# Building more lane masks on VectorE, splitting the main weights later, and comparing ranks instead of keys

## The chip, the cores and the metric

The kernel runs on one core of a Trainium2 chip. The metric is the device time of one execution in microseconds. Before the change three runs gave 727.18, 727.04 and 724.49 us, median 727.04.

The core's engines run independently and meet through semaphores: PE (TensorE, matrix products into PSUM), DVE (VectorE), ACT (ScalarE), POOL (GpSimd) and SP (SyncE, which here only issues DMAs). Each engine works through its own queue strictly in order.

## The reference

The operation is one layer of a graph network with 50,000 nodes, 256 features, 12,500 edges and 8 relations, all in 32-bit floats:

```
hx   = einsum('ni,rio->rno', x, weight)          # only rows (edge_type, src) are used
msg  = hx[edge_type, src]
agg  = segment_sum(msg, dst, 50000)              # dst is sorted
y    = x + agg * sqrt(0.5) + bias + (x @ loop_weight) * sqrt(0.5)
out  = (y - mean(y)) / sqrt(var(y) + 1e-5)       # per row
```

## The kernel before

Nodes are processed as 98 blocks of 512 rows, each block as two "pairs" of 128-row tiles. For every pair PE turns x (L1157), ACT copies the turned rows (L1013), and PE multiplies with the main weight `w_main` (L1189), which is the loop weight times sqrt(0.5) plus the identity, with its row means taken out, so that the product already has mean zero. To keep 32-bit accuracy at the fast rate, w is split into `w_high` and `w_low`, x likewise (DVE, L789), and three products are added. The first 18 pairs ("held", or raw pairs) are different: they are multiplied unsplit with `w_main`, stored unnormalised, and loaded again later for the normalisation, because the list of nodes with edges isn't known yet.

**Start-up.** Two lists must be made from the 12,500 edges, laid out as 128 partitions by 98 columns, in 14 groups of 7 columns:
- *Sort groups* order the edges by relation into 105 message tiles. DVE builds 0/1 masks for a group in three instructions (`build_sort`: L756, L758, L761), and PE adds them up (L1229). DVE may build group k only when PE has done sort group k-2. When all 14 are done, DVE makes the lists (L771 to L778), and POOL gathers x rows by them.
- *Flag groups* mark which rows receive an edge. ACT builds columns (L1018), and for each of the 98 edge columns a lane mask of 128x128 16-bit elements is made: those of groups 0 to 3 by DVE (`build_lanes`, L730), those of groups 4 to 13, 70 masks, by POOL (L602), in column order. PE multiplies the two (L1223) and waits for a group's seven masks at its first product.

`startup` writes the common order of PE and ACT: in iteration k PE does sort group k-2, then a flag group, then the raw pairs of the iteration (from k = 1 one pair, number k + 3). Flag group k stands in iteration k up to group 10; groups 11, 12 and 13 stand in iterations 12, 14 and 16. ACT follows one pair behind PE. DVE's order is: prepare `w_main`, `w_high`, `w_low` (L699 to L718), a scan over the edges (L720), lane groups 0 and 1, positions, then sort group 0, lane group 2, sort group 1, lane group 3, and sort groups 2 to 13. PE's first product waits for `w_ready` = 2, which is the end of L718.

**After start-up.** An order written out by `schedule` fixes "slots" for PE: slot 18 is the first pair multiplied in split form; slot 22 the first message pair (gathered x rows times a relation's weights). Before slot 22 DVE must have split the relation weights (`split_low`, L783). Between slots 18 and 22 DVE works off: `low` of pairs 18 and 19, the offset list (L901 to L904), the flags (L906 to L909), then `low`, statistics and `split_low` in turn. POOL gathers the message rows (L566) and scatters the messages to DRAM in edge order (L573).

**Fix stage.** From about 420 us, 99 fix tiles are mixed in. A fix tile is a window of 127 consecutive edges plus the one before. DVE compares the node number of each row with that of each column (`same_keys`, L838) and PE multiplies the 0/1 matrix with the 128 messages (L1214), which gives every row the sum of its node's messages. The node numbers along the columns come from a small DRAM table, `key_table`, one row per window, which SP loads broadcast to all partitions, eight windows at a time (L478), into `keys`; the ones along the rows (`row_key`) are turned on PE (L1265) at slot 24, between the steps of `prepare_lists` (DVE, L870 on). POOL gathers the raw rows to be corrected (L590) and scatters the finished ones (L595).

Of the kernel before, what the change touches and what calls it, by code (L numbers as in the profile page):

```python
# [35 lines left out]
POOL_LANES = 4  # L36
# [29 lines left out]
def gnn_layernorm_kernel(nc, x, src, dst, rel, weight, bias, loop_weight, out):  # L66
# [71 lines left out]
    key_table = nc.dram_tensor("key_table", (FTP, P), F32).ap()  # L138
    padded_dst = nc.dram_tensor("padded_dst", (KEYS,), I32).ap()

    with ExitStack() as ctx:
# [20 lines left out]
        keys = sb("keys", [P, 2, UNIT, P], F32)  # L162
# [11 lines left out]
        row_key = sb("row_key", [P, FTP], F32)  # L174
        w_offset = sb("w_offset", [1, MTP], I32)
# [27 lines left out]
        lane_of = keys[:, :, :, :].rearrange("p a b d -> p (a b d)")[:, 0:GROUP * P].bitcast(F16).rearrange("p (c l) -> p c l", l=P)  # L203
# [39 lines left out]
        key_row = placed[:, 0:P]  # L243
# [35 lines left out]
        w_ready = sem("w_ready")  # L279
        scale_made = sem("scale_made")  # L280
# [28 lines left out]
        keys_loaded = [sem(f"keys_loaded{i}") for i in range(2)]  # L309
        key_rows_ready = sem("key_rows_ready")  # L310
        key_table_out = sem("key_table_out")
# [18 lines left out]
        own_keys_loaded = sem("own_keys_loaded")  # L330
# [77 lines left out]
        def startup(step_f, step_s, step_m, late):  # L408

            for k in range(-1, GROUPS + 4):  # L410
                if 2 <= k < GROUPS + 2:
                    step_s(k - 2)
                for group in range(GROUPS):
                    if k == group + max(0, group - 10):
                        step_f(group)
                for m in raw_pairs(k - late):
                    step_m(m)
# [13 lines left out]
        def _(sp):  # L431
# [44 lines left out]
            def load_keys(u):  # L476
                size = min(UNIT, FTP - u * UNIT)
                sp.dma_start(keys[:, u % 2, 0:size, :].rearrange("p t k -> p (t k)"),  # L478
                             key_table[u * UNIT:u * UNIT + size, :].rearrange("t k -> (t k)").partition_broadcast(P)).then_inc(keys_loaded[u % 2], 16)
# [4 lines left out]
            for s in range(len(slots) + STORE_LATE):  # L484
                kind, n, fs = at_slot(s)
                if kind == "m" and n % 2 and n // 2 + BLOCK_RING < BLOCKS:
                    sp.wait_ge(turned, s + 1)
                    load_block(n // 2 + BLOCK_RING)
                if s < HOLD + 5 and s >= 5 and s % 2:
                    store_block((s - 5) // 2)  # L490
                if s - STORE_LATE in block_end and s - STORE_LATE >= HOLD:
                    store_block(block_end[s - STORE_LATE])
                if s == HOLD + 2:
                    sp.wait_ge(flag_grouped, GROUPS)
                    sp.wait_ge(group_sorted, GROUPS)
                    sp.dma_start(key_i[0:FTP, :], windows).then_inc(keys_in, 16)
                    sp.dma_start(next_i[0:FTP, :], after).then_inc(keys_in, 16)
                if s == LISTS_AT + 4:
                    sp.wait_ge(key_rows_ready, 1)
                    sp.dma_start(key_table, key_row[0:FTP, :]).then_inc(key_table_out, 16)  # L500
                if s == LISTS_AT + 10:
                    sp.wait_ge(key_table_out, 16)
                    for u in range(2):
                        load_keys(u)
                if s - 7 in late_at:
                    store_late(late_at[s - 7])
                if s + 4 in late_at:
                    load_late(late_at[s + 4])
                if s == WINDOWS_AT:
                    for j in range(MPAIRS - OUT_RING, MPAIRS):  # L510
                        sp.wait_ge(scattered[j % OUT_RING], scatters_done(j))
                    for i in range(6):
                        load_window(i)
                for f in fs:
                    if f + 6 < FT:
                        wait(sp, f_product, f - 1)
                        load_window(f + 6)
                    if f % UNIT == UNIT - 1 and f // UNIT + 2 < UNITS:
                        sp.wait_ge(same_built, f + 1)
                        load_keys(f // UNIT + 2)  # L520
# [6 lines left out]
            with sp.If(needs_repair(sp)):  # L527
                sp.wait_ge(repair_open, 1)
                with sp.Fori(0, FTP) as i:
                    sp.wait_ge(own_keys_used, i + 1)  # L530
                    past(sp, sp_past)
                    sp.dma_start(own_keys, padded_dst[bass.ds(i * RUN, P)].partition_broadcast(P)).then_inc(own_keys_loaded, 16)
# [124 lines left out]
        def _(dve):  # L657
# [21 lines left out]

            dve.wait_ge(rel_in, 32)  # L680
# [153 lines left out]
            def same_keys(i):  # L834
                if i % UNIT == 0:
                    dve.wait_ge(keys_loaded[(i // UNIT) % 2], 16 * (i // UNIT // 2 + 1))
                wait(dve, f_product, i - WINDOW_RING + 1)
                nc.vector.tensor_scalar(same[:, i % WINDOW_RING, :], keys[:, (i // UNIT) % 2, i % UNIT, :], row_key[:, i:i + 1], None, ALU.is_equal).then_inc(same_built, 1)  # L838
# [31 lines left out]
            def prepare_lists(k):  # L870
                if k == 0:
                    dve.wait_ge(keys_in, 32)
                    nc.vector.tensor_copy(key_f[0:FTP, :], key_i[0:FTP, :])
                    link(nc.vector.tensor_copy(next_f[0:FTP, :], next_i[0:FTP, :]))
                    link(nc.vector.tensor_tensor(key_eq[0:FTP, :], key_f[0:FTP, :], next_f[0:FTP, :], ALU.is_equal))
                    link(nc.vector.scalar_tensor_tensor(out=key_at[0:FTP, :], in0=key_eq[0:FTP, :], scalar=float(SKIP), in1=key_f[0:FTP, :], op0=ALU.mult, op1=ALU.add))
                    nc.vector.memset(key_at[0:FTP, 0:1], float(SKIP)).then_inc(keys_ready, 1)
                    link(nc.vector.tensor_copy(key_row[0:FTP, :], key_f[0:FTP, :]))
                    nc.vector.tensor_copy(key_row[0:FTP, 0:1], key_f[0:FTP, RUN:P]).then_inc(key_rows_ready, 1)
# [11 lines left out]
                if k == 3:  # L891
                    dve.wait_ge(keys_turned, 1)
                    link(nc.vector.tensor_scalar(disorder[:, :], misc_ps[:, 384:385], 0.5, float(SKIP), ALU.is_gt, ALU.mult))
                    nc.vector.tensor_copy(repair_flag[:, :], disorder[0:1, :]).then_inc(flag_ready, 1)
                    nc.vector.tensor_copy(row_key[:, :], misc_ps[:, 128:128 + FTP]).then_inc(fix_lists_ready, 1)
# [17 lines left out]
            for s in range(HOLD, len(slots) + 6):  # L913
# [21 lines left out]
                if s == f_at[0] - 3:  # L935
                    for i in range(3):
                        same_keys(i)
                for f in fs:
                    if f + 3 < FT:
                        same_keys(f + 3)  # L940
# [10 lines left out]
            with dve.If(needs_repair(dve)):  # L951
# [7 lines left out]
                with dve.Fori(0, FTP) as i:  # L959
# [8 lines left out]
                    dve.wait_ge(own_keys_loaded, 16 * i + 16)  # L968
# [169 lines left out]
        def _(pe):  # L1138
# [93 lines left out]
            def first_pair(q):  # L1232
                if q == 0:
                    pe.wait_ge(w_ready, 2)
# [77 lines left out]
```

## Time and profile before

| | |
|---|---|
| profiled execution | 727.0 us |
| its span | 725.0 us |
| median of three runs | 727.04 us (724.49 to 727.18) |
| mean granted PE clock | 0.955 |
| PE busy | 88% of the span |
| DVE busy | 77% |
| POOL busy | 71% |
| ACT busy | 66% |
| DMA | 182.68 MB, mean 252 GB/s |

The busy shares are averages over stages with different limits. The start-up ends at about 115 us; the message stage lasts to about 420 us, the fix stage to about 705 us.

### The profile page before, as it was taken

The numbers are of one execution on the slowest core, as the hardware profiler recorded it, in microseconds if no ns is written. First come the engines' busy times: TensorE is split into PE (matmuls) and PEld (weight loads), VectorE is DVE, ScalarE is ACT, GpSimd is POOL, SyncE is SP. The second block draws the span as 40 slices with busy tenths as digits, with TensorE's granted clock in tenths as the row PEclk, the third lists the DMA queues.
The fourth block names the chain that finished last, engine by engine and source line by source line (L and its number), as shares of the span: only waits on it lengthen the run. The fifth ranks groups of instructions, "written<-read, shape, count | busy, mean of one in ns | idle before, by whom it ended". The sixth has DMA issues, their size and how long they took to land. (4 is left out here: it accounts for less than half of the span.)

```text
span 725.0 us, 15648 instructions
## 1 busy us (share of the span) xinstructions
PE 637.4 (88%) x4510; PEld 567.9 (78%) x4510; DVE 555.3 (77%) x1825; ACT 476.1 (66%) x1140; POOL 514.3 (71%) x496
## 2 busy tenths in 40 slices
PE   1998786998999899999999999999999999999440
PEld 1776566998999899999999998888787888888310
DVE  5999568676777676666666799889898999999650
ACT  3599256567676667656565667777777777777640
POOL 4999996777777777777776604667676667677573
PEclk9999799999999999999999999999999999999755
DMA  5633125798898897877777799889999999997621
GB/s 177 216 116 117 51 81 172 238 341 307 313 313 291 306 312 280 274 261 242 234 250 244 222 296 301 296 278 335 320 319 301 323 336 331 328 333 267 216 97 43
DMA packets 69953, 182.68 MB, mean 252 GB/s; under 512 B 12730, under 2 KB 28512, under 8 KB 69871
## 3 DMA queue, kind: packets, MB, share of 16 engines
q1 hardware_dynamic: 49727, 133.52, 54.7%
q0 software_dynamic: 19584, 47.23, 20.2%
q10 hardware_dynamic: 560, 0.92, 0.4%
q8 instruction: 41, 0.67, 0.4%
q14 instruction: 41, 0.34, 0.1%
HBM read 104.98 MB, written 82.97 MB: 259 GB/s over the span
## 5 line engine op out<-in xcount | busy, mean ns | idle before, releaser
L789 DVE TENSOR_TENSOR xt_low<-xt_ps,xt_high 128x512 fp32r<-128x512 f32 x231 | 158.3, 686 | 90.6 <-ACT xt_high L1013 89.5
L1189 PE MATMUL y_ps<-w_high,xt_high 128*128 128x256 f32 x712 | 201.7, 283 | 0.0
L1189 PE MATMUL y_ps<-w_high,xt_low 128*128 128x256 f32 x712 | 201.4, 283 | 0.0
L1189 PE MATMUL y_ps<-w_low,xt_high 128*128 128x256 f32 x712 | 201.3, 283 | 0.0
L595 POOL DMA_INDIRECT out_rows<-y_fix,fix_at x99 | 99.2, 1002 | 82.1 <-ACT y_fix L1085 61.4
L1013 ACT ACTIVATE xt_high<-xt_ps 128x512 fp32r<-128x512 f32 x231 | 136.1, 590 | 27.8 <-PE xt_ps L1157 27.4
L1051 ACT ACTIVATE y_out<-y_ps,rstd 128x256 f32<-128x256 f32 x356 | 147.5, 469 | 0.2 <-DVE rstd L827 0.2
L1157 PE MATMUL xt_ps<-ident,x_in 128*128 128x128 f32 (+1 forms) x784 | 121.3, 279 | 23.6 <-DMA x_in<-in_x 7.5
L1189 PEld LDWEIGHTS y_ps<-w_high,xt_low 128*128 128x128 f32 x712 | 135.9, 191 | 7.8
L1189 PEld LDWEIGHTS y_ps<-w_low,xt_high 128*128 128x128 f32 x712 | 136.4, 192 | 0.6
L566 POOL DMA_INDIRECT gathered<-in_x,src_at x105 | 110.1, 1049 | 37.2 <-issue 27.1
L1189 PEld LDWEIGHTS y_ps<-w_high,xt_high 128*128 128x128 f32 x712 | 136.2, 191 | 0.0
L796 DVE BATCH_NORM_STATS2 stats<-y_ps 128x6 f32<-128x256 f32 x356 | 133.9, 418 | 0.0
L573 POOL DMA_INDIRECT message_rows<-message_out,edge_at x105 | 106.5, 1014 | 36.4 <-issue 30.8
L590 POOL DMA_INDIRECT y_fix<-out_rows,fix_at x99 | 100.7, 1017 | 35.4 <-issue 34.8
L1157 PEld LDWEIGHTS xt_ps<-ident,x_in 128*128 128x128 f32 (+1 forms) x784 | 93.2, 144 | 28.9 <-issue 19.4
L1180 PE MATMUL y_ps<-bias_rows,ones_r 128*128 128x512 f32 x196 | 99.1, 506 | 0.8 <-ACT y_out L1051 0.7
L1037 ACT ACTIVATE std<-masked,eps 128x4 f32<-128x4 f32 x89 | 26.3, 296 | 110.1 <-DVE masked L813 104.9
L1214 PE MATMUL y_ps<-message_in,same 128*128 128x256 f32 x198 | 69.5, 435 | 23.5 <-ACT message_in L1074 20.9
L1085 ACT ACTIVATE y_fix<-y_fix,fix_shift,fix_rstd 128x256 f32<-128x256 f32 x99 | 53.5, 590 | 20.9 <-DVE fix_shift L867 20.9
L1189 PE MATMUL y_ps<-w_rel_low,xt_high 128*128 x212 | 64.7, 305 | 2.7 <-DVE w_rel_low L783 2.7
L1214 PEld LDWEIGHTS y_ps<-message_in,same 128*128 128x128 f32 x198 | 31.6, 201 | 41.2 <-issue 39.2
(166 smaller groups left out, 1060.1 us busy)
## 6 DMA issues: line engine op xcount, KB each, us to landing
out_rows<-y_out SPq DMA_DIRECT2D x97, 512.0 KB
x_in<-in_x SPq DMA_DIRECT2D x96, 512.0 KB, 5.3
message_in<-message_rows SPq DMA_DIRECT2D x99, 128.0 KB, 5.0
keys<-key_table SPq DMA_DIRECT2D x12, 512.0 KB, 7.2
column_of<-out_rows SPq DMA_DIRECT2D x9, 512.0 KB, 7.0
out_rows<-column_of SPq DMA_DIRECT2D x9, 512.0 KB, 4.3
w_rel<-in_L_gnn_weight SPq DMA_DIRECT2D x1, 2048.0 KB, 11.0
gathered<-in_x,src_at POOLq DMA_INDIRECT x105
```

The costliest lines, as they stand in the source:

```text
L566: nc.gpsimd.indirect_dma_start(gathered[:, c % (2 * ROWS_RING), :], None, x, bass.IndirectOffsetOnAxis(ap=src_at[:, c:c + 1], axis=0), bou ...
L573: nc.gpsimd.indirect_dma_start(message_rows, bass.IndirectOffsetOnAxis(ap=edge_at[:, c:c + 1], axis=0), message_out[:, c % (2 * OUT_RING), ...
L590: nc.gpsimd.indirect_dma_start(y_fix[:, i % FIX_RING, :], None, out[0:rows, :], bass.IndirectOffsetOnAxis(ap=fix_at[:, i:i + 1], axis=0), ...
L595: nc.gpsimd.indirect_dma_start(out, bass.IndirectOffsetOnAxis(ap=fix_at[:, i:i + 1], axis=0), y_fix[:, i % FIX_RING, :], None, bounds_chec ...
L789: nc.vector.tensor_tensor(xt_low[:, q % XT_RING, :], xt_ps[q % 2][:, :], xt_high[:, q % XT_RING, :].bitcast(F32), ALU.subtract).then_inc(l ...
L796: last = nc.vector.bn_stats(stats[:, ln_slot(b), 2 * (m % 2) + t, :], product_tile(m_at[m], t))
L1013: nc.scalar.activation(to, xt_ps[q % 2][:, :], ACT.Copy).then_inc(copied, 1)
L1051: last = nc.scalar.activation(y_tile(m, t), product_tile(m_at[m], t), ACT.Copy, scale=rstd[:, ln_slot(b), i:i + 1])
L1157: last = nc.tensor.transpose(xt_ps[q % 2][:, at_column:at_column + parts], rows[t][:, k * P:(k + 1) * P], ident[0:parts, 0:parts])
L1180: nc.tensor.matmul(y_ps[bank[q]][:, :], ones_r[:, :], bias_rows[:, :], start=True, stop=False)
L1189: return nc.tensor.matmul(to, xt[:, at_row:at_row + P], w, start=start, stop=stop)
L1214: nc.tensor.matmul(f_tile(i), same[:, i % WINDOW_RING, :], message_in[:, i % WINDOW_RING, :], start=True, stop=True).then_inc(f_product, 1)
```

## The change

Three edits:
1. `POOL_LANES` is 6: DVE builds the lane masks of groups 0 to 5, POOL those of groups 6 to 13. In `startup` flag group k stands in iteration k for all 14 groups.
2. `w_high` and `w_low` are made after the lists (`w_high` before `low(18)`, `w_low` after `low(19)`), under a semaphore of their own, `w_split`. PE's first raw pair waits for `w_ready` = 1, and slot 18 for `w_split` = 2. The copies to `bias_rows` and `ones_r` stand ahead of the wait for the edge types.
3. The table holds 16-bit ranks: within its window every edge gets the count of different node numbers ahead of it, by a scan over "differs from the next". DVE compares ranks.

```diff
-POOL_LANES = 4
+POOL_LANES = 6
...
-                for group in range(GROUPS):
-                    if k == group + max(0, group - 10):
-                        step_f(group)
+                if 0 <= k < GROUPS:
+                    step_f(k)
...
+            nc.vector.tensor_copy(bias_rows[:, :], zero[:, :])
+            nc.vector.tensor_copy(ones_r[:, :], ones[:, :])
+
             dve.wait_ge(rel_in, 32)
...
-            nc.vector.tensor_copy(bias_rows[:, :], zero[:, :])
-            nc.vector.tensor_copy(ones_r[:, :], ones[:, :])
...
-            nc.vector.tensor_copy(bias_high[:, :], bias_b[:, :])
-            link(nc.vector.tensor_copy(w_high[:, :], w_main[:, :]))
+            link(nc.vector.tensor_copy(bias_high[:, :], bias_b[:, :]))
...
-            nc.vector.tensor_tensor(w_low[:, :], w_main[:, :], w_high[:, :].bitcast(F32), ALU.subtract).then_inc(w_ready, 1)
...
+            nc.vector.tensor_copy(w_high[:, :], w_main[:, :]).then_inc(w_split, 1)
             low(HOLD)
             low(HOLD + 1)
+            dve.wait_ge(w_split, 1)
+            nc.vector.tensor_tensor(w_low[:, :], w_main[:, :], w_high[:, :].bitcast(F32), ALU.subtract).then_inc(w_split, 1)
...
-                    pe.wait_ge(w_ready, 2)
+                    pe.wait_ge(w_ready, 1)
...
+                if s == HOLD:
+                    pe.wait_ge(w_split, 2)
...
-        keys = sb("keys", [P, 2, UNIT, P], F32)
+        ranks = sb("ranks", [P, 2, UNIT, P], F16)
...
-                    link(nc.vector.tensor_copy(key_row[0:FTP, :], key_f[0:FTP, :]))
-                    nc.vector.tensor_copy(key_row[0:FTP, 0:1], key_f[0:FTP, RUN:P]).then_inc(key_rows_ready, 1)
+                    link(nc.vector.tensor_scalar(key_step[0:FTP, :], key_eq[0:FTP, :], -1.0, 1.0, ALU.mult, ALU.add))
+                    link(nc.vector.tensor_tensor_scan(key_rank[0:FTP, :], key_step[0:FTP, :], key_step[0:FTP, :], 0.0, ALU.add, ALU.max))
+                    link(nc.vector.tensor_tensor(key_rank[0:FTP, :], key_rank[0:FTP, :], key_step[0:FTP, :], ALU.subtract))
+                    link(nc.vector.tensor_copy(rank_row[0:FTP, :], key_rank[0:FTP, :]))
+                    nc.vector.tensor_copy(rank_row[0:FTP, 0:1], key_rank[0:FTP, RUN:P]).then_inc(rank_rows_ready, 1)
...
-                nc.vector.tensor_scalar(same[:, i % WINDOW_RING, :], keys[:, (i // UNIT) % 2, i % UNIT, :], row_key[:, i:i + 1], None, ALU.is_equal).then_inc(same_built, 1)
+                nc.vector.tensor_scalar(same[:, i % WINDOW_RING, :], ranks[:, (i // UNIT) % 2, i % UNIT, :], row_rank[:, i:i + 1], None, ALU.is_equal).then_inc(same_built, 1)
...
+                    pe.wait_ge(rank_rows_ready, 1)
+                    nc.tensor.transpose(misc_ps[:, 0:FTP], key_rank[0:FTP, :], ident[0:FTP, 0:FTP])
```

## Rows read from the trace of the kernel before

**Rows 1.** The page's first line: span and number of instructions.

```profile
span 725.0 us, 15648 instructions
```

**Rows 2.** Sums by stretch: stretch, its length, each engine's busy us, clock, DMA share, GB/s.

```profile
140.00:420.00 280.00, 271.15 (x2201) 263.60 (x2200) 192.34 (x635) 182.01 (x433) 208.32 (x204) 1.00 0.83 279
...
480.00:660.00 180.00, 173.01 (x1182) 148.95 (x1181) 165.11 (x651) 135.21 (x355) 123.58 (x123) 1.00 0.96 324
```

**Rows 3.** Table of waits: who waited for whom, us in total, times, longest.

```profile
PE y_ps L1223 <- POOL message_in L602: 9.9, 2, 7.4
...
PE y_ps L1223 <- ACT column_of L1018: 3.3, 1, 3.3
```

**Rows 4.** Timeline (start, length, engine, line, operation, count [idle before]): DVE before the scan.

```profile
15.56 0.50 DVE L710 CAST bias_rows<-zero 128x512 fp32r<-128x512 f32 x1
...
16.11 0.37 DVE L712 TENSOR_SCALAR bias_b<-bias_b,work 128x256 f32<-128x256 f32 x1
...
17.06 0.41 DVE L715 CAST w_high<-w_main 128x512 fp32r<-128x512 f32 x1
...
18.27 0.75 DVE L718 TENSOR_TENSOR w_low<-w_main,w_high 128x512 fp32r<-128x512 f32 x1
...
18.95 1.78 DVE L720 TENSOR_TENSOR_SCAN work<-work 128x784 f32<-128x784 f32 x1
```

**Rows 5.** Timeline, steady start-up: DVE's last lane group, third instruction of sort groups 3 and 9.

```profile
40.46 1.29 DVE L730 TENSOR_SCALAR y_fix<-work 128x128 f16<-128x128 f16 x7
...
47.93 2.56 DVE L761 TENSOR_TENSOR gathered<-gathered,work 128x2226 f16<-128x2226 f16 x1
...
74.14 2.56 DVE L761 TENSOR_TENSOR gathered<-gathered,work 128x2226 f16<-128x2226 f16 x1
```

**Rows 6.** Timeline of POOL alone, five stretches: its lane masks, back to back.

```profile
12.39 28.53 POOL L602 TENSOR_SCALAR y_fix<-work 128x128 f16<-128x128 f16 x28 [8.28 <-DVE work L694]
...
36.06 5.55 POOL L602 TENSOR_SCALAR y_fix<-work 128x128 f16<-128x128 f16 x3
...
37.42 3.50 POOL L602 TENSOR_SCALAR y_fix<-work 128x128 f16<-128x128 f16 x1
...
42.95 17.49 POOL L602 TENSOR_SCALAR y_fix<-work 128x128 f16<-128x128 f16 x6
...
77.14 7.56 POOL L602 TENSOR_SCALAR message_in<-work 128x128 f16<-128x128 f16 x13
```

**Rows 7.** Timeline of PE's weight loads at and after the long wait.

```profile
77.28 0.10 PEld L1223 LDWEIGHTS y_ps<-column_of,y_fix 128*128 128x128 f16 x1 [7.71 <-issue]
...
83.44 1.00 PEld L1229 LDWEIGHTS y_ps<-gathered,keys 128*128 128x128 f16 x7
...
87.98 0.99 PEld L1229 LDWEIGHTS y_ps<-gathered,keys 128*128 128x128 f16 x7
...
91.33 1.00 PEld L1229 LDWEIGHTS y_ps<-gathered,keys 128*128 128x128 f16 x7
```

**Rows 8.** Timeline from the last sort group to the first message slot.

```profile
108.23 0.99 PEld L1229 LDWEIGHTS y_ps<-gathered,keys 128*128 128x128 f16 x7
...
109.60 0.49 DVE L771 CAST work<-y_ps 128x318 int32<-128x318 f32 x1 [6.91 <-PE y_ps L1229]
...
111.54 1.28 DVE L789 TENSOR_TENSOR xt_low<-xt_ps,xt_high 128x512 fp32r<-128x512 f32 x2
...
119.03 0.69 DVE L789 TENSOR_TENSOR xt_low<-xt_ps,xt_high 128x512 fp32r<-128x512 f32 x1 [0.78 <-ACT xt_high L1013]
...
127.33 0.52 PE L1189 MATMUL y_ps<-w_rel_low,xt_high 128*128 x1 [2.68 <-DVE w_rel_low L783]
```

**Rows 9.** DVE's timeline behind the first list step; DMA issues; L838 in ns, min/median/max.

```profile
131.67 0.69 DVE L789 TENSOR_TENSOR xt_low<-xt_ps,xt_high 128x512 fp32r<-128x512 f32 x1 [1.01 <-ACT xt_high L1013]
...
keys<-key_table SPq DMA_DIRECT2D x12, 512.0 KB, 7.2
...
L838 DVE TENSOR_SCALAR same<-keys,row_key x99: 274/281/478, 417.7 to 698.1; 128x128 f32<-128x128 f32 x99
```

More of the change, by code:

```diff
@@ L137, in gnn_layernorm_kernel @@
     message_rows = nc.dram_tensor("message_rows", (MROWS, D), F32).ap()
-    key_table = nc.dram_tensor("key_table", (FTP, P), F32).ap()
+    rank_table = nc.dram_tensor("rank_table", (FTP, P), F16).ap()
     padded_dst = nc.dram_tensor("padded_dst", (KEYS,), I32).ap()
@@ L174, in gnn_layernorm_kernel @@
         row_key = sb("row_key", [P, FTP], F32)
+        row_rank = sb("row_rank", [P, FTP], F32)
         w_offset = sb("w_offset", [1, MTP], I32)
@@ L202, in gnn_layernorm_kernel @@
         FIELDS = 3
-        lane_of = keys[:, :, :, :].rearrange("p a b d -> p (a b d)")[:, 0:GROUP * P].bitcast(F16).rearrange("p (c l) -> p c l", l=P)
+        lane_of = ranks[:, :, :, :].rearrange("p a b d -> p (a b d)")[:, 0:2 * GROUP * P].rearrange("p (c l) -> p c l", l=P)
         sort_space = gathered[:, :, :].rearrange("p a d -> p (a d)").bitcast(F16)
@@ L242, in gnn_layernorm_kernel @@
         key_f, next_f, key_eq, key_at = (onehot[:, i * P:(i + 1) * P] for i in range(2, 6))
-        key_row = placed[:, 0:P]
+        key_rank, key_step = placed[:, 0:P], placed[:, P:2 * P]
+        rank_row = placed[:, 2 * P:2 * P + P // 2].bitcast(F16)
         w_mean = scratch(2 * KT)
@@ L279, in gnn_layernorm_kernel @@
         w_ready = sem("w_ready")
+        w_split = sem("w_split")
         scale_made = sem("scale_made")
@@ L308, in gnn_layernorm_kernel @@
         message_loaded = [sem(f"message_loaded{i}") for i in range(WINDOW_RING)]
-        keys_loaded = [sem(f"keys_loaded{i}") for i in range(2)]
-        key_rows_ready = sem("key_rows_ready")
-        key_table_out = sem("key_table_out")
+        ranks_loaded = [sem(f"ranks_loaded{i}") for i in range(2)]
+        rank_rows_ready = sem("rank_rows_ready")
+        rank_table_out = sem("rank_table_out")
         same_built = sem("same_built")
@@ L329, in gnn_layernorm_kernel @@
         repair_open = sem("repair_open")
-        own_keys_loaded = sem("own_keys_loaded")
+        own_ranks_loaded = sem("own_ranks_loaded")
         own_keys_used = sem("own_keys_used")
@@ L475, in _, with load_ranks @@
             after = bass.AP(tensor=padded_dst.tensor, offset=1, ap=[[RUN, FTP], [1, P]])
-            def load_keys(u):
+            def load_ranks(u):
                 size = min(UNIT, FTP - u * UNIT)
-                sp.dma_start(keys[:, u % 2, 0:size, :].rearrange("p t k -> p (t k)"),
-                             key_table[u * UNIT:u * UNIT + size, :].rearrange("t k -> (t k)").partition_broadcast(P)).then_inc(keys_loaded[u % 2], 16)
+                sp.dma_start(ranks[:, u % 2, 0:size, :].rearrange("p t k -> p (t k)"),
+                             rank_table[u * UNIT:u * UNIT + size, :].rearrange("t k -> (t k)").partition_broadcast(P)).then_inc(ranks_loaded[u % 2], 16)
             def load_window(i):
@@ L498, in _ @@
                 if s == LISTS_AT + 4:
-                    sp.wait_ge(key_rows_ready, 1)
-                    sp.dma_start(key_table, key_row[0:FTP, :]).then_inc(key_table_out, 16)
+                    sp.wait_ge(rank_rows_ready, 1)
+                    sp.dma_start(rank_table, rank_row[0:FTP, :]).then_inc(rank_table_out, 16)
                 if s == LISTS_AT + 10:
-                    sp.wait_ge(key_table_out, 16)
+                    sp.wait_ge(rank_table_out, 16)
                     for u in range(2):
-                        load_keys(u)
+                        load_ranks(u)
                 if s - 7 in late_at:
@@ L519, in _ @@
                         sp.wait_ge(same_built, f + 1)
-                        load_keys(f // UNIT + 2)
+                        load_ranks(f // UNIT + 2)
             for i in range(2):
@@ L531, in _ @@
                     past(sp, sp_past)
-                    sp.dma_start(own_keys, padded_dst[bass.ds(i * RUN, P)].partition_broadcast(P)).then_inc(own_keys_loaded, 16)
+                    sp.dma_start(own_keys, padded_dst[bass.ds(i * RUN, P)].partition_broadcast(P)).then_inc(own_ranks_loaded, 16)
                     with sp.Fori(0, CHUNKS // 2) as c:
@@ L832, in reciprocals_held, with same_ranks @@
                 nc.vector.reciprocal(rstd[:, ln_slot(b), :], std[:, ln_slot(b), :]).then_inc(held_scale, 1)
-            def same_keys(i):
+            def same_ranks(i):
                 if i % UNIT == 0:
-                    dve.wait_ge(keys_loaded[(i // UNIT) % 2], 16 * (i // UNIT // 2 + 1))
+                    dve.wait_ge(ranks_loaded[(i // UNIT) % 2], 16 * (i // UNIT // 2 + 1))
                 wait(dve, f_product, i - WINDOW_RING + 1)
-                nc.vector.tensor_scalar(same[:, i % WINDOW_RING, :], keys[:, (i // UNIT) % 2, i % UNIT, :], row_key[:, i:i + 1], None, ALU.is_equal).then_inc(same_built, 1)
+                nc.vector.tensor_scalar(same[:, i % WINDOW_RING, :], ranks[:, (i // UNIT) % 2, i % UNIT, :], row_rank[:, i:i + 1], None, ALU.is_equal).then_inc(same_built, 1)
             def add_rows(i):
@@ L894, in prepare_lists @@
                     nc.vector.tensor_copy(repair_flag[:, :], disorder[0:1, :]).then_inc(flag_ready, 1)
+                    nc.vector.tensor_copy(row_rank[:, :], misc_ps[:, 0:FTP])
                     nc.vector.tensor_copy(row_key[:, :], misc_ps[:, 128:128 + FTP]).then_inc(fix_lists_ready, 1)
                     nc.vector.tensor_scalar(fix_at[:, :], misc_ps[:, 256:256 + FTP], disorder[:, 0:1], None, ALU.add).then_inc(fix_lists_ready, 1)
+            nc.vector.tensor_copy(w_high[:, :], w_main[:, :]).then_inc(w_split, 1)
             low(HOLD)
             low(HOLD + 1)
+            dve.wait_ge(w_split, 1)
+            nc.vector.tensor_tensor(w_low[:, :], w_main[:, :], w_high[:, :].bitcast(F32), ALU.subtract).then_inc(w_split, 1)
             ge = rel_ge[0:1, :].rearrange("p (k r) -> p k r", r=R - 1)
@@ L936, in _ @@
                     for i in range(3):
-                        same_keys(i)
+                        same_ranks(i)
                 for f in fs:
                     if f + 3 < FT:
-                        same_keys(f + 3)
+                        same_ranks(f + 3)
                 if s in late_at:
@@ L967, in _ @@
                     key = row_key[:, bass.ds(i, 1)]
-                    dve.wait_ge(own_keys_loaded, 16 * i + 16)
+                    dve.wait_ge(own_ranks_loaded, 16 * i + 16)
                     dve.wait_ge(repair_done, i + 1)
```

## The prediction

> **What bounds the kernel now.** I read the sums by stretch first. From 140 to 420 us PE is busy 271.15 of 280 us, and in the fix stage, 480 to 660 us, 173.01 of 180 with DVE at 165.11 of 180 [rows 2]. Both stages pass on a shift of their start almost whole; neither contains the work that the change moves. The profiled execution is 727.0 us with a span of 725.0 [rows 1], so 2.0 us lie around the span, and the median of the three runs, 727.04, is the same time.
>
> The table of waits then names the start-up. PE stood 9.9 us for lane masks that GpSimd makes (L602), the longest wait 7.4, and 3.3 us for the last flag group's columns, which ACT makes late because the code gives the last three flag groups a lag [rows 3]. The timeline shows the rest: PE starts its first products only after w_low (L718) [rows 4]; with everything flowing it takes 4.54 us per iteration (sort group, flag group, one raw pair: 83.44 to 87.98) [rows 7], and DVE a sort group in 4.37 us ((74.14 - 47.93) / 6) [rows 5]. The last sort group starts at 108.23, DVE begins the lists at 109.60, and PE starts the first message slot at 127.33, after 2.68 us of waiting for DVE's split weights [rows 8]. From there on all is a steady stream. So the question is when DVE reaches the lists, and what it does between there and 127.33.
>
> **GpSimd's real pace.** One row decides the case. While DVE builds sort groups without a pause, GpSimd makes 6 masks in 17.49 us: 2.92 us each, 1.5 per sort group. A single mask lasts 3.50 us there. With DVE idle it makes 13 in 7.56 us, 0.58 each. With a sort group and a group of DVE lane masks in turn it makes 3 masks in 5.55 us. Its 28th mask ends at 12.39 + 28.53 = 40.92 [rows 6]. DVE's seven lane masks (L730) take 1.29 us, about 1.25 of its stream with the overlaps [rows 5].
>
> The single mask of 3.50 us began at 37.42, when one of DVE's two-input instructions was running; it outlived that one and ended after the next. So each mask costs GpSimd the passage of two DVE instructions out of three per sort group [rows 6]. The Trainium skill ("SBUF — State Buffer", section "SBUF: two separate sides") calls the shared port pair an exclusive lock held for the whole instruction, so that the loser waits for that instruction to end. Read plainly, it would let one mask through per DVE instruction, three per sort group; the trace shows half of that. What three per group would give is a rival below.
>
> **The change, part by part.**
>
> *Raw weights first.* The two constant copies (L710, L711: 16.11 - 15.56 = 0.55 us) move into DVE's idle time before 8.4 us; w_high leaves the front (about 0.33 to 0.44: its wait moves to bias_high), and w_low too (18.95 - 18.27 = 0.68) [rows 4]. DVE's scan and PE's first pair come 1.6 us earlier. That helps only if DVE or PE bounds the end of the start-up. Two costs come back later: w_high (0.4) and w_low (0.7) now stand between the lists and the rest of DVE's chain, +1.1 us.
>
> *Eight groups on GpSimd.* It makes 56 masks instead of 70, and DVE 14 more, 2 x 1.25 = 2.5 us of its stream. DVE ended sort group 9 at 74.14 + 2.56 = 76.70 [rows 5]. Now that is 76.70 - 1.6 + 2.5 = 77.6, and group 12, three periods of 4.38 later, 90.75.
> PE, first held by DVE (sort group 3 ended at 50.49, so group 4 is ready at 50.49 + 4.37 - 1.6 + 2.5 = 55.8 [rows 5]) and then at its own 4.54, would reach iteration 12 at 55.8 + 6 x 4.54 = 83.0 and, a sort group later, ask for flag group 12 at 84.0. That group needs 7 x 7 = 49 masks of GpSimd.
> How many has it? By the scan it has one mask fewer than before (1.6 us less time). So mask 27 ends at 40.92 - 1.6 = 39.3, during what is now sort group 1. The lane masks behind it give one more, 28 at 40.0. Sort group 2, lanes, sort group 3, lanes give 6: 34 masks at 51.1. Then DVE builds sort groups 4 to 12 without a pause: 9 x 1.5 = 13.5, so with its position in the pattern mask 48 ends 0.4 after group 12, at 91.1, and mask 49 at 91.7. Flag group 11 (42 masks, at 73.5) is in time; flag group 12 is 7.7 us late.
> In that wait DVE runs out of work, since group 13 may not be built before PE has done sort group 11, which stands behind the flag group in PE's queue. So the old stall (7.71 us before 77.28 [rows 7]) returns, later and once: masks 50 to 56 follow at 0.58 each by 95.8, ahead of flag group 13.
> After such a stall PE needed 83.44 - 77.28 = 6.16 us from the release to the next sort group, 1.6 more than in flow [rows 7]. So: 91.75 + 6.15 = 97.9 (sort group 11, flag group 13, pair), + 4.54 = 102.4 (sort group 12, no flag group; that iteration lasted 91.33 - 87.98 = 3.35 [rows 7]), + 3.35 = 105.8 (sort group 13; DVE has built it by 103.7), and 109.60 - 108.23 = 1.37 to the lists: **107.15 against 109.60, 2.45 us earlier.**
>
> *No lag of the flag groups.* Flag group 13 no longer follows the sort (the 3.3 us wait goes). What is late next: PE's slot 18 needs w_low, 1.94 + 0.4 + 1.2 + 0.7 = 4.3 us after the lists begin, at about 111.5, some 4 us earlier than before. But slot 22 waits for the split weights at the end of DVE's chain, and there DVE's own work counts: 127.33 - 109.60 = 17.73 us, of which 0.78 was waiting for ACT [rows 8] and goes, as PE now runs ahead, plus the 1.1 us moved in: 18.05. Slot 22 starts at 107.15 + 18.05 = 125.2, **2.1 us earlier**; PE's gain of 4 becomes a longer wait there. Bounds: w_high and w_low in DVE's first idle spot would give 1.1 more; the 0.78 staying takes 0.8.
>
> *Ranks.* DVE gets four 100x128 instructions at the first list step, about 1.1 us, beside a DVE idle of 1.01 us just behind it [rows 9], plus one small PSUM copy and one PE transpose: 0, bounds 0 and +1.3. A rank load moves 256 KB instead of 512, 13 of them [rows 9], off SP's queue and not awaited by anyone in the table: 0 again. If loads did set the pace, the most it could bring is all of PE's idle time in the fix stage, 7.0 us [rows 2]; the nearest rows, waits of PE for ACT and not for x, speak for 0 to 2. The 99 comparisons (281 ns [rows 9]) with a 16-bit input and 32-bit output are a form the trace lacks: from no change to one element at a time, 2.56 us / 2226 x 128 = 0.147 us against half, +0.07 each [rows 5, 9].
>
> Sum: 727.0 - 2.1 = 724.9. Allowing 0.2 for lighter DMA: **724.7 us**.
>
> **Rivals.**
> A. *GpSimd keeps up* (three masks per sort group, or enough time gained on DVE's own mask groups). Then PE's 4.54 bounds: iteration 14 at 55.8 + 8 x 4.54 = 92.1, sort group 13 at 95.5, lists at 96.8, 12.8 us earlier; minus 0.3 for DVE's chain: **714.5**. For it: 14 masks fewer is a fifth of the load. Against: 6 masks in 17.49 us [rows 6], while PE wants 7 in 4.54.
> B. *Data traffic counted in the fix stage*: 3 MB less at the stage with the highest DMA share, 0.96 [rows 2]. A further 3 us: **721.5**. Against: in that stage's table of waits PE never waits for x rows.
> C. *Slower: the mixed-width comparison.* DVE at L838 in the fix stage, 99 x 0.07 = 6.9 us more. It decides if DVE, busy 92% there [rows 2], is the real pacemaker from 480 us on: 724.7 + 6.9 = **731.6**. Against: PE is busier still in that stage, 96% [rows 2].
> D. *The stall moves by a step*: if a mask falls one position otherwise in DVE's pattern, the release is 0.6 earlier or 2 later. That belongs to the forecast's range, 722.5 to 727.
>
> **How the numbers follow.** 0.5% is about what can be told from no change: under 723.4 is faster, over 730.7 slower. Forecast with D 74%, of which a quarter falls below 723.4, since the single terms (restart after the stall, DVE's chain) are uncertain by 1 to 2 us together; A 7%, B 11%, C 4%, something unnamed on either side 4%. Faster 0.38, same 0.57, slower 0.05. The range is 719 to 728; A's and C's times are left out.
>
> **What would show it.** Right: one long PE wait for L602, 6 to 9 us, before flag group 12 near 84 to 92 us; GpSimd at 1.5 masks per sort group until then; lists near 107; the wait for w_rel_low longer, near 4 us; PE's first pair near 17.4. Wrong: no PE wait on L602 at all and lists before 100 (A); PE's idle time in the fix stage clearly under 7 us (B); comparisons over 0.33 us (C).

## Result and profile after

The changed kernel's median is 723.48 us over 16 runs (720.77 to 725.72), that of the kernel before 725.77 us over 16 runs (723.50 to 727.18). The ratio is 0.9967, with a 95% interval of 0.9954 to 0.9980: 2.4 us faster by the ratio and 2.3 by the medians, where 2.3 were forecast. The time of 724.7 us that was forecast started from 727.0; over 16 runs the kernel before is 1.2 us faster than that, and the changed kernel 1.2 us faster than the forecast. The profiled executions differ by more than the medians, a span of 720.9 us against 725.0 [rows 1]: that of the kernel before (727.0) lies 1.2 us above its median, that of the changed kernel (722.59) 0.9 below.

The first view is the table of waits of the changed kernel, PE's rows between 60 and 125 us (us in total, times, longest). It answers to [rows 3]:

```profile
PE y_ps L1231 <- POOL message_in L604: 7.7, 1, 7.7
PE xt_ps L1165 <- DVE xt_low L790: 3.2, 1, 3.2
PE xt_ps L1165 <- DMA gathered<-in_x,src_at: 2.4, 1, 2.4
PE y_ps L1197 <- DVE w_rel_low L784: 0.4, 1, 0.4
```

The two waits for GpSimd's masks (L604 is now the mask line) have become one of 7.7 us. The wait for ACT's columns is gone. Two new ones stand in its place, for `low(18)` (3.2 us) and for gathered rows (2.4 us), and the wait for the split relation weights has shrunk from 2.68 [rows 8] to 0.4 us.

The second view is the timeline of the changed kernel. It answers to [rows 4, 6, 7, 8] (start, length, engine, line, operation, count, [idle before]; the POOL rows are merged runs of masks from timelines of POOL alone):

```profile
17.40 1.11 PE L1165 MATMUL xt_ps<-ident,x_in 128*128 128x128 f32 x4 [5.49 <-DVE bias_rows L718]
...
52.63 38.46 POOL L604 TENSOR_SCALAR message_in<-work 128x128 f16<-128x128 f16 x13
...
88.24 2.46 DVE L762 TENSOR_TENSOR gathered<-gathered,work 128x2226 f16<-128x2226 f16 x1
...
91.65 2.90 POOL L604 TENSOR_SCALAR message_in<-work 128x128 f16<-128x128 f16 x5
...
91.81 2.46 PE L1231 MATMUL y_ps<-column_of,message_in 128*128 128x394 f16 x7 [7.71 <-POOL message_in L604]
...
96.92 1.00 PEld L1237 LDWEIGHTS y_ps<-gathered,ranks 128*128 128x128 f16 x7
...
98.29 0.93 DVE L757 TENSOR_TENSOR gathered<-work 128x742 f16<-128x742 f16 x1 [7.58 <-PE y_ps L1237]
...
101.44 1.00 PEld L1237 LDWEIGHTS y_ps<-gathered,ranks 128*128 128x128 f16 x7
...
104.80 1.00 PEld L1237 LDWEIGHTS y_ps<-gathered,ranks 128*128 128x128 f16 x7
...
106.17 0.49 DVE L772 CAST work<-y_ps 128x318 int32<-128x318 f32 x1 [3.42 <-PE y_ps L1237]
...
108.11 0.42 DVE L903 CAST w_high<-w_main 128x512 fp32r<-128x512 f32 x1
...
109.65 0.68 DVE L907 TENSOR_TENSOR w_low<-w_main,w_high 128x512 fp32r<-128x512 f32 x1
...
119.91 1.12 PE L1165 MATMUL xt_ps<-ident,gathered 128*128 128x128 f32 x4 [2.43 <-DMA gathered<-in_x,src_at]
...
123.37 0.60 PE L1165 MATMUL xt_ps<-ident,x_in 128*128 128x128 f32 x4
...
124.38 0.38 PE L1197 MATMUL y_ps<-w_rel_low,xt_high 128*128 x1 [0.41 <-DVE w_rel_low L784]
```

Read from the top. PE's first pair starts at 17.40 instead of 19.07, and that lead is worth nothing at the end. GpSimd makes 13 masks in 38.46 us while DVE builds sort groups, 2.96 us each against 2.92 in the 6 of [rows 6]. The pace is the same: single masks of 3.50, 1.95 and 3.34 us come in turn in both kernels, three in 8.74 us. DVE ends sort group 12 at 90.70 and has nothing left to do, since group 13 waits for PE. In this stall PE stands idle for 7.71 us, DVE for 7.58 and ACT for 7.62. At that moment masks come at 0.58 us each (5 in 2.90), flag group 12 is released at 91.81, and PE needs three more iterations to reach the lists at 106.17, 3.43 us earlier than before. Slot 22 starts at 124.38, 2.95 us earlier.

Third, the comparisons of the fix stage and the loads for them, which answer to [rows 9] (ns min/median/max, first and last start; then KB each and us to landing):

```profile
L839 DVE TENSOR_SCALAR same<-ranks,row_rank x99: 278/282/537, 413.7 to 694.0; 128x128 f32<-128x128 f16 x99
...
ranks<-rank_table SPq DMA_DIRECT2D x12, 256.0 KB, 5.9
```

The comparison costs 282 ns against 281. From the first to the last of them it is 280.3 us, where it was 280.4. Half the bytes changed nothing there.

### The profile page after: what moved, and what is told of

Its sections match the earlier page's. It is cut to its first block and busy times, and to the rows that moved or that the text cites. A ratio compares the mean times of both kernels' runs of the same rounds, so it can differ in the third digit from the quotient of the medians.

```text
span 720.9 us, 15655 instructions
## 1 busy us (share of the span) xinstructions
PE 634.5 (88%) x4511; PEld 564.4 (78%) x4511; DVE 558.8 (78%) x1843; ACT 475.5 (66%) x1140; POOL 502.3 (70%) x482
## 5 line engine op out<-in xcount | busy, mean ns | idle before, releaser
L1165 PEld LDWEIGHTS xt_ps<-ident,x_in 128*128 128x128 f32 (+1 forms) x784 | 91.7, 142 | 29.1 <-issue 21.6
L604 POOL TENSOR_SCALAR message_in<-work 128x128 f16<-128x128 f16 x32 | 65.1, 2051 | 0.0
```

What stands on the lines that cost most here:

```text
L1165: last = nc.tensor.transpose(xt_ps[q % 2][:, at_column:at_column + parts], rows[t][:, k * P:(k + 1) * P], ident[0:parts, 0:parts])
```

## The experiments

All ratios are against the kernel before. Nine kernels were run.

| kernel | median us | ratio (95% interval) | lists at | slot 22 at |
|---|---|---|---|---|
| changed kernel | 723.48 | 0.9967 (0.9954 to 0.9980) | 106.17 | 124.38 |
| lag put back | 713.54 | 0.9831 (0.9813 to 0.9850) | 97.83 | 115.73 |
| eight lane groups on DVE | 715.24 | 0.9853 (0.9830 to 0.9876) | 98.44 | 116.25 |
| sort group in four instructions | 720.57 | 0.9922 (0.9900 to 0.9945) | 104.87 | 123.26 |
| raw weights first alone | 725.83 | 0.9997 (0.9982 to 1.0013) | 110.12 | 127.92 |
| six lane groups alone | 715.27 | 0.9849 (0.9828 to 0.9870) | 98.27 | 116.06 |
| six lane groups and no lag | 723.67 | 0.9968 (0.9953 to 0.9983) | 108.54 | 127.07 |
| ranks alone | 725.01 | 0.9987 (0.9973 to 1.0001) | 108.90 | 126.69 |
| lag, seven groups, w split on GpSimd | 715.72 | 0.9862 (0.9841 to 0.9883) | 98.93 | 118.03 |
| lag, seven groups | 713.92 | 0.9839 (0.9819 to 0.9860) | 97.82 | 115.62 |

The two columns on the right come from one profiled execution of each kernel, and that is less exact than a median. From slot 22 to the end of the span the traces take 594.8 to 598.0 us. The kernel before and the two with six lane groups alone, with and without the lag, have the same code there and take 597.7, 594.8 and 595.2 us. Where in its spread an execution lies differs too: six lane groups alone was profiled at 712.63, 2.6 us below its median, and the kernel with the split on GpSimd at 717.70, 2.0 above. The start-up can shift as a whole: DVE's scan, behind the same code, starts at 18.95 us in the kernel before, 19.37 and 19.95 in the two with six lane groups alone, and 18.32 in the one with the ranks alone, each as much later or earlier as the loads of the edges had landed.

**The lag put back.** One part of the change undone:

```diff
-                if 0 <= k < GROUPS:
-                    step_f(k)
+                for group in range(GROUPS):
+                    if k == group + max(0, group - 10):
+                        step_f(group)
```

> The changed kernel with one part undone: flag groups 11, 12 and 13 stand in iterations 12, 14 and 16 again, with six groups of lane masks on DVE. Theory (the removed lag is what re-creates the stall): PE now does sort groups 11 and 12 before it asks for flag group 12, so DVE never runs out of work. DVE ends sort group 12 near 90.7 and group 13 near 95.1; PE asks for flag group 12 near 91.5 to 92 and gets mask 49 near 93, a wait of at most 2 us; sort group 13 starts near 97.5 and the lists near 99, against 106.2 with the lag removed. Flag group 13 comes last but is covered by DVE's chain of 18 us between the lists and slot 22. Total: 6 to 7 us less than the changed kernel, near 717. Rival (GpSimd's lateness is a debt that has to be paid wherever the flag group stands): the wait for L604 stays 6 us or more, lists near 106, total within 1 us of the changed kernel. Second rival (the lag delays ACT's last columns and through them PE): lists early, but slot 18 late, PE waiting 3 us or more for column_of, total not under 722.

Its timeline, PE and DVE near the end of the start-up:

```profile
90.55 1.01 DVE L758 TENSOR_TENSOR gathered<-work 128x742 f16<-128x742 f16 x1
...
93.10 1.34 PE L1232 MATMUL y_ps<-column_of,message_in 128*128 128x394 f16 x7 [1.28 <-POOL message_in L605]
...
97.83 0.49 DVE L773 CAST work<-y_ps 128x318 int32<-128x318 f32 x1 [2.65 <-PE y_ps L1238]
...
101.11 1.82 PE L1232 MATMUL y_ps<-column_of,message_in 128*128 128x394 f16 x5 [3.32 <-ACT column_of L1027]
...
115.73 0.38 PE L1198 MATMUL y_ps<-w_rel_low,xt_high 128*128 x1 [2.91 <-DVE w_rel_low L785]
```

DVE goes straight on to sort group 13 at 90.55; with the lag removed it began that group at 98.29. GpSimd is late in both: mask 49 comes at 91.7 in the changed kernel, and here, where DVE doesn't pause, at 92.9, so that PE goes on at 93.10. What differs is what stands behind the waiting instruction in PE's queue. The wait for ACT's last columns, 3.3 us, is back and does no harm, for PE has until 115.73. The first theory holds and both rivals fall. The gain against the changed kernel is 9.9 us in the medians and 8.65 us at slot 22, more than the 6 to 7 expected. Of that, 1.2 us are the lists, at 97.83 and not at 99, and 1.3 lie behind slot 22, where the code is the same.

**Eight lane groups on DVE, no lag.** `POOL_LANES = 8` in the changed kernel.

> The changed kernel with eight groups of lane masks on DVE and six on GpSimd (42 masks), no lag. Theory: DVE's stream grows by 2 x 1.25 us, and every lane group lets GpSimd finish one and a half masks more, so mask 42 is done near 68 us, long before flag group 13 is asked for near 90. No PE wait on L604. DVE bounds the start-up: sort group 13 ends at 80.1 + 4 x 4.37 = 97.6, lists near 99. Total 7 us less than the changed kernel, near 716.5. Rival (DVE's own time is what counts): 2.5 us more than the changed kernel, near 726. Rival (waits for GpSimd persist in some other form): a wait on L604 of over 2 us and lists after 103.

PE never waits for L604 and the lists come at 98.44, as the first theory had it. GpSimd finishes its 42 masks at 67.1 and idles 34 us:

```profile
62.21 4.87 POOL L604 TENSOR_SCALAR same<-work 128x128 f16<-128x128 f16 x2
101.44 1.25 POOL L568 DMA_INDIRECT gathered<-in_x,src_at  x1 [34.36 <-DVE edge_at L779]
```

So there are two ways out of the stall: fewer masks on the slow engine, or an order in which its lateness hits little. DVE's 2.5 us more, by themselves, were no loss against the changed kernel. PE does wait 1.41 us for gathered rows here, ahead of slot 22.

**A sort group in four instructions.** The third instruction, of 2226 elements, is cut into 3 and 4 columns:

```diff
+                for a, n in ((0, 3), (3, 4)):
+                    part = slice((k % 2) * GROUP + a, (k % 2) * GROUP + a + n)
...
-                nc.vector.tensor_tensor(tile_of[:, to, :, :], ...)
+                    last = nc.vector.tensor_tensor(tile_of[:, part, :, :], ...)
```

> The changed kernel with the third instruction of every sort group (L762, 2226 elements) cut into two (3 and 4 columns), so that a sort group is four two-input instructions on DVE in nearly the same time, 4.37 + 0.1 us. Theory (a GpSimd mask costs the passage of two DVE instructions): two masks per sort group instead of one and a half, 2.2 us per mask where DVE is busy without pause; single masks of about 1.9 to 2.7 us and none of 3.5. The wait before flag group 12 shrinks to 1 to 2 us; because DVE then goes on to sort group 13 at once, mask 56 is late instead (near 97), and PE waits 5 to 7 us before flag group 13. Lists near 107, total within 1.5 us of the changed kernel. Rival (the port is shared in proportion to time: GpSimd gets a fixed share of DVE's busy time): 2.9 us per mask as before, the one wait before flag group 12 unchanged at 7 to 8 us. Rival (one mask per DVE instruction, as the rule of an exclusive lock reads): four per sort group, no wait at all, lists near 97 to 98.

POOL's masks in that kernel, a merged run, then all of them by duration, then PE's wait:

```profile
55.50 33.75 POOL L604 TENSOR_SCALAR message_in<-work 128x128 f16<-128x128 f16 x15
...
L604 POOL TENSOR_SCALAR message_in<-work x32: 705/2176/2568, 29.5 to 86.9; 128x128 f16<-128x128 f16 x32
...
93.89 1.80 PE L1235 MATMUL y_ps<-column_of,message_in 128*128 128x394 f16 x5 [4.39 <-POOL same L604]
```

A mask now takes 33.75 / 15 = 2.25 us and none over 2.57; in the kernel before it was 2.92 with single ones of 3.50 [rows 6], and in the changed kernel, against which this one differs in that cut alone, three in 8.74 us. DVE's sort group takes 4.48 us instead of 4.37, so it is two masks per group instead of one and a half. A fixed share of time is ruled out, and one mask per instruction would have given 1.1 us each. Two instructions per mask is what the rows show. Single masks beside DVE's instructions in the changed kernel (rows of two timelines, by start) show it directly:

```profile
84.27 3.34 POOL L604 TENSOR_SCALAR message_in<-work 128x128 f16<-128x128 f16 x1
86.30 0.92 DVE L757 TENSOR_TENSOR gathered<-work 128x742 f16<-128x742 f16 x1
87.14 1.17 DVE L759 TENSOR_TENSOR ranks<-work 128x896 f16<-128x896 f16 x1
87.59 3.50 POOL L604 TENSOR_SCALAR message_in<-work 128x128 f16<-128x128 f16 x1
88.24 2.46 DVE L762 TENSOR_TENSOR gathered<-gathered,work 128x2226 f16<-128x2226 f16 x1
91.07 0.59 POOL L604 TENSOR_SCALAR message_in<-work 128x128 f16<-128x128 f16 x1
```

The mask of 87.59 starts while L759 runs, outlives it and ends at 91.09, 0.39 us after the end of the L762 behind it; the one before ends at 87.61, 0.39 us after L757. Why it is two instructions, no run shows. The Trainium skill ("SBUF — State Buffer", section "SBUF: two separate sides") has the loser of the shared port pair wait for one instruction to end; both kernels here show two. The stall moved to flag group 13, as expected, but was 4.4 us and not 5 to 7; the 1 to 2 us expected before flag group 12 are absent. The lists came at 104.87 and not near 107, and the total was 2.9 us below the changed kernel, outside the 1.5 allowed. Only 1.1 of these are there at slot 22.

**Raw weights first, alone.** The kernel before with the constant copies early, `w_high` and `w_low` behind the lists, and `w_ready` = 1.

> The kernel before with the weights' part alone: constant copies early, w_high and w_low behind the lists, first pair after w_ready = 1; four lane groups on DVE, lag kept, 32-bit keys. Theory: PE's first pair starts near 17.4 instead of 19.1 and DVE is 1.6 us ahead, but the start-up ends when GpSimd's masks 42, 63 and 70 allow; these come about 1 us earlier. Lists near 108.5 instead of 109.6, and w_high and w_low then stand in DVE's chain, 1.1 us more, less 0.8 of waiting for ACT. Total: no difference that can be told, -1 to +0.5 us. Rival (the front of the start-up is on the path): 1.6 to 2 us less.

The total is as expected, no difference. The lists were not: 110.12, half a microsecond later than before, instead of 108.5. PE waited 8.0 and 3.6 us for L603 instead of 7.4 and 2.5, so the lead of 1.7 us at the front went into longer waits for masks, whole. Flag groups 11 to 13 keep their lag in this kernel, and PE still waited 2.3 us for gathered rows ahead of slot 22.

**Six lane groups alone.** `POOL_LANES = 6` in the kernel before.

> The kernel before with six groups of lane masks on DVE and nothing else: lag kept, weights split in front, 32-bit keys. Theory (the lanes and the kept lag carry all of the gain): DVE's stream ends 1.6 us later than in the run with the lag put back, so the lists come near 99.4; DVE's chain to slot 22 is 1.1 us shorter, so slot 22 starts near 116.3. Total within 1 us of that run's 713.5, near 714. Rival (the early raw weights are needed for it): 716 or more. Rival (the ranks matter): 716 or more as well, told apart by the run with the ranks alone.

Slot 22 starts at 116.06, as expected, and 715.27 lies 1.7 us above the run with the lag put back; the two intervals overlap. So the raw weights and the ranks together bring nothing that can be told, 1.7 us by these medians.

**Six lane groups and no lag.** The same with the lag removed as in the change.

> The kernel before with six groups of lane masks on DVE and without the lag of flag groups 11 to 13, nothing else. Theory: the stall before flag group 12 returns as in the full change, 6 to 8 us on L602 near 85 to 93; lists near 107, slot 22 near 124.5. Total 723 to 724, 9 to 10 us above the same kernel with the lag. Rival (the stall came from DVE's earlier start with the raw weights first): no wait over 3 us, total near 714.

This kernel and the last differ in the lag alone and by 8.4 us. With the lag, PE has no wait for L602 left at all in that stretch and reaches slot 22 at 116.06. Without it, one row of its timeline tells all:

```profile
93.69 0.81 PE L1222 MATMUL y_ps<-column_of,message_in 128*128 128x394 f16 x2 [7.12 <-POOL message_in L601]
```

The one constant is a gain of 1.5%, and the lag's removal takes most of it away, with the raw weights moved or not. The lists came at 108.54, not 107, and slot 22 at 127.07, not 124.5, with a wait of 3.2 us for gathered rows ahead of it. 1.0 us of both is the late start of this execution. The total was as expected, since from slot 22 on this trace is 2.4 us shorter than that of the kernel before; the slot times alone would have shown a gain of only 0.3 us.

**Ranks alone.** The kernel before with the 16-bit table.

> The kernel before with the 16-bit ranks alone. Theory: the rank loads and comparisons are off the path, the four added DVE instructions are covered: start-up as before to 0.1 us, the distance between events of the fix stage unchanged to 0.2 us, total no difference that can be told (ratio 0.998 to 1.002). Rival (DMA traffic counts in the fix stage): 2 to 3 us less, PE's idle time there shorter by as much. Rival (mixed-width comparison slower): L839 over 330 ns and up to 7 us more.

The interval, 0.9973 to 1.0001, is that of no clear difference. The lists came 0.7 us earlier, not within 0.1: 0.63 of that stands at DVE's scan already, ahead of everything that differs. In the fix stage every event compared lies 2.1 us earlier than before, at 417.7 and at 698.1 alike: nothing is gained within it. Those 2.1 us had formed by 180 us, ahead of any rank comparison, and the kernels with six lane groups alone, which have no ranks, gained as much and more on the kernel before in that stretch. The rivals fall.

**Lag, seven groups, and the split of w on GpSimd.** `w_high` and `w_low` follow GpSimd's last mask, and DVE's chain loses both.

> The changed kernel with the lag put back, seven groups of lane masks on DVE, and w_high and w_low made by GpSimd behind its 49 masks instead of by DVE behind the lists. Theory: no PE wait on L604 or under 0.5 us, DVE's stream the bound: sort group 13 ends near 96.4, lists near 97.7 to 98; DVE's chain to slot 22 loses 1.1 us, so slot 22 starts near 114.8 and the total is 1 us below the run with the lag put back, near 712.5. Rival (slot 22 is held by the gathers, which start no earlier): slot 22 near 115.7, PE waits over 1 us for gathered rows, total 713 to 714. Rival (GpSimd's w_low takes so long under DVE's instructions that the gathers start late): total over 714.5.

```profile
89.85 2.62 POOL L609 CAST w_high<-w_main 128x512 fp32r<-128x512 f32 x1
91.91 1.33 DVE L763 TENSOR_TENSOR gathered<-work 128x742 f16<-128x742 f16 x1
92.55 1.82 POOL L611 TENSOR_TENSOR w_low<-w_main,w_high 128x512 fp32r<-128x512 f32 x1
93.17 2.15 DVE L765 TENSOR_TENSOR ranks<-work 128x896 f16<-128x896 f16 x1
...
98.93 0.49 DVE L778 CAST work<-y_ps 128x318 int32<-128x318 f32 x1 [1.08 <-PE y_ps L1240]
...
113.42 1.11 PE L1168 MATMUL xt_ps<-ident,gathered 128*128 128x128 f32 x4 [3.16 <-DMA gathered<-in_x,src_at]
```

The same two instructions of DVE in the kernel with lag and seven groups, which differs from this one in the split alone:

```profile
91.99 0.92 DVE L758 TENSOR_TENSOR gathered<-work 128x742 f16<-128x742 f16 x1
92.83 1.08 DVE L760 TENSOR_TENSOR ranks<-work 128x896 f16<-128x896 f16 x1
```

A miss: 715.72 against the 712.5 expected. Beside GpSimd's split, DVE's two instructions of sort group 13 took 3.5 us instead of 2.0. PE waited for that group, and the lists came 1.11 us later than with seven groups (98.93 against 97.82), which is what the move was to save. So was the first gather, at 101.93 against 100.81. The third reading had GpSimd as the one that is held up; its two instructions are over long before the gathers, and it was DVE that lost. Then comes a wait of 3.16 us for gathered rows, as in the second reading, though it cost more than that reading allowed. Why the rows took longer to land isn't settled, and the execution profiled is 2.0 us above the median, so the median may hold less of it.

**Lag and seven groups**, the split on DVE again.

> The changed kernel with the lag put back and seven groups of lane masks on DVE. Theory: with six groups the masks were only 1.3 us late, and that wait lay in front of a sort group for which DVE had been the bound anyway; a seventh group removes the wait (mask 49 near 85 to 90, ahead of the last flag group) and adds 1.25 us to DVE's stream. Lists between 97.8 and 99, slot 22 at 115.7 to 117, total equal to or up to 1.5 us above the run with the lag put back (713.5): 713.5 to 715. Rival (GpSimd's 1.3 us were still on the path): 1 us or more below it, 712.5 or less.

The lists come at 97.82, against 97.83 with six groups, and the wait on L605 is gone. The times are as expected, the reason given for them is not. With six groups PE had done sort group 12 and stood 1.28 us before flag group 12, until 93.10, and DVE had ended sort group 13 at 95.05, well before PE took it up at 96.67. GpSimd's last lateness was on the path. With seven groups DVE ends sort group 12 so much later that PE again starts flag group 12 at 93.10, without a wait:

```profile
92.13 1.13 PE L1238 MATMUL y_ps<-gathered,ranks 128*128 128x318 f16 x7 [0.68 <-DVE gathered L763]
93.10 1.34 PE L1232 MATMUL y_ps<-column_of,message_in 128*128 128x394 f16 x7
```

One delay was traded for another of the same size. 713.92 and 713.54 can't be told apart. The version with the lag put back, with six groups or seven, is the best found, 1.7% below the kernel before.

## Why the prediction was right

*GpSimd's pace.* Counting masks against DVE's instructions gave mask 48 at 91.1, mask 49 at 91.7 and the release at 91.75. The trace has 91.09 for the end of the 48th (52.63 + 38.46), 91.67 for the 49th and 91.81. DVE's sort group 12 was to end at 90.75 and ended at 90.70. Had the case been judged by the number of masks alone, a fifth fewer, the answer would have been rival A: 714.5. The run of four instructions shows the rule behind the count.

*From the release to the lists.* 15.4 us were taken and 14.36 measured. The term that was off is the restart, 6.16 us taken from [rows 7] and 5.11 measured (91.81 to 96.92). PE's granted clock shows why, in stretches of 2 us of the kernel before, then of the changed kernel (busy us, clock, DMA share, GB/s):

```profile
80.00:82.00 2.00, 2.00 (x7) 0.50 0.00 0
82.00:84.00 2.00, 2.00 (x9) 0.74 0.00 0
...
90.00:92.00 2.00, 0.19 (x1) 0.50 0.00 0
92.00:94.00 2.00, 2.00 (x7) 0.50 0.00 0
94.00:96.00 2.00, 2.00 (x9) 0.63 0.00 0
96.00:98.00 2.00, 2.00 (x14) 1.00 0.85 201
```

In both kernels the clock had fallen to 0.5, which is 1.2 GHz, in the idle time. In the kernel before it was back at 2.4 GHz near 83, some 5.7 us after the release at 77.28; here it was back between 95 and 96, less than 4 us after the release. The eight products with `w_main` took 2.98 us there and 1.95 here. Why it came back sooner no run shows. The next iterations (4.52 and 3.36 us) were right.

*The chain behind the lists.* 18.05 us to slot 22 were worked out, 18.21 measured. The sum is right, its last link is not: PE was to wait 4 us for the split weights and waited 0.4 us. It had lost 2.4 us before, at 119.91, to gathered rows that hadn't landed, and 1.4 more because the clock fell in that wait, to 0.50 from 120 to 122: from 119.91 to the next pair at 123.37 it took 3.46 us, where the same pair took 2.10 before. Together that is the forecast's 4 us, and the wait for the weights had room for it, so the sum was out by only 0.2 us. The prediction named no wait for gathered rows.

What made it is open. With the lag put back it is gone, and slot 22 waits 2.91 us for the weights, as before, which suggests that flag group 13 held PE back while the rows landed. But raw weights alone and the split on GpSimd have the lag and wait 2.3 and 3.2 us for rows all the same. In the six traces with such a wait PE asked for these rows 7.8 to 8.9 us after GpSimd's first gather and got them after 10.0 to 11.5; in the five without, it took them after 9.1 to 9.4. So asking early explains 1.6 us at most, and the rows also landed later.

*The tail of the sum.* Slot 22 came 2.95 us early against 2.1 forecast; the medians differ by 2.3. In the profiled execution another 1.1 us came up during the message stage, and from 414 us on the events compared lie 4.0 us earlier. The ranks-alone run drifted against the kernel before by more than a microsecond there, and the two with six lane groups alone, with the same code as the kernel before in that stage, by more than two. So one execution's message stage isn't good to a microsecond. The mechanism forecast is the one seen; that the sizes meet at 2.3 and 2.4 us, with the restart out by 1.05 us and single traces of the same code apart by up to 2.8, owes much to luck.

*Ranks.* The 0.2 us allowed for lighter DMA has nothing behind it. B and C are refuted by 280.3 against 280.4 us and 282 against 281 ns.

*What the prediction missed* is that it had named the cause of the returned stall, sort group 11 behind flag group 12 in PE's queue, and still called the lag's removal the end of a 3.3 us wait. The lag was the part of the old code that made the mask edit worth 1.5%.

## What to carry to other kernels

When work moves off a slow engine, don't ask how much less it has, but when its n-th result comes and what stands behind the instruction that waits for it: an in-order queue turns one late mask into idle time on three engines. An odd-looking delay in a hand-written order may be a cushion; test it by itself before it goes. And measure the parts of a bundled change apart, for here one was worth 11 us, one took away 8 to 10, and two were worth nothing that can be told. A time read from one trace can be out by more than the gain looked for, so the medians decide.

## What the runs showed of the hardware

A GpSimd mask that takes 0.58 us alone takes as long as it needs to pass two of DVE's two-input instructions: 2.92 us with three instructions per 4.37 us, 2.25 us with four per 4.48. Cutting one long DVE instruction in two shortened GpSimd's mask by 23%. DVE's own instructions did not lengthen beside these masks: the three of a sort group took 0.92, 1.17 and 2.46 us beside them, and 0.93, 1.09 and 2.47 us in the changed kernel's last group, with GpSimd idle. Beside GpSimd's two instructions on 128x512 f32, the cast (2.62 us) and the subtraction with two inputs (1.82 us), two of them did: 1.33 us instead of 0.92 and 2.15 instead of 1.08. DVE's comparison with 16-bit input took 282 ns, with 32-bit input 281.
